# A two-layer gated attention and expert kernel: the work of the first attention and routing reordered half by half, expert rows weighted before they are stored, zeros written in larger pieces

## The chip, the cores and the metric

The kernel runs on 1 core of one Trainium2 chip. The metric is device time in microseconds (us), the median of 3 runs. The core has TensorE (PE in the profile, its weight loads PEld), VectorE (DVE), ScalarE (ACT), GpSimd (POOL) and SyncE (SP), each with its own in-order instruction list, and 16 DMA engines that all of them share.

## The reference, cut to what matters

`x` is 64 batches x 64 tokens x 128 features (4096 tokens); `ctx` has the same shape. Two layers follow each other.

```python
x = x + tanh(g_xattn[0]) * L0_xattn(layernorm(x), ctx)   # pooled, additive attention
x = x + tanh(g_ffn[0])   * L0_ffn(layernorm(x))          # 8 experts, top 2, relu, biases
x = x + tanh(g_xattn[1]) * L1_xattn(layernorm(x), ctx)   # softmax attention, 16 heads of 8
x = x + tanh(g_ffn[1])   * L1_ffn(layernorm(x))          # 8 equal chunks of the sorted slots, gelu

# L0_xattn: queries = xq@Wq+bq; a softmax over the sequence pools them to one row a batch (pooled_q);
# keys = ctx@Wk+bk; the softmax of (keys*pooled_q)@Wka pools the keys (pooled_k);
# out = (((ctx@Wv+bv)*pooled_k)@Wt+bt + queries)@Wp+bp
# L0_ffn: logits = x@W_router+b; softmax over the two largest gives a weight w per token and expert
#   out[token] = sum over its two experts of w * (relu(x@W1[e]+b1[e])@W2[e]+b2[e])
# L1_ffn: the 8192 (token, expert) slots sorted by expert, cut into 8 equal chunks, each through
#   its expert with gelu; rows times their weight, added at their token
```

## The kernel before

**Tiling.** The 4096 tokens are 32 tiles of 128. Four tiles are a chunk (`NC` = 8 chunks, `CHUNK` = 512 tokens), two chunks a pair (`NP` = 4), and four chunks a half (0 or 1). The residual `X` and the normalised `XN` stay in SBUF. The stages are: attention 0 with routing 0 (0 to 268 us), the experts of layer 0 (`experts(0)`, 40 tiles of 256 slots, to 411 us), combining their rows and making query parts for attention 1 (to about 511 us), attention 1 with routing 1 under it (to about 768 us), the experts of layer 1 (32 tiles, to 888 us), and the last combine and output.

**Order in the first stage.** All engines walk through one list written out by hand, `ORDER` (line 349), and each does its part of every step in that order; semaphores count how often a step was done. The steps: `load c` transposes chunk c of `XN` and of the context on PE, ACT copies both out of PSUM, PE makes the pooling logits of the queries. In the before version DVE also normalises a pair at `load` of an even chunk. `logits r a`, `weights r a`, `pool r a`, `heads r a` are the softmax and the pooling of half `a`, for the queries (`r` = 0) or the keys (`r` = 1): DVE shifts, ACT takes exp, DVE weighs, PE transposes, DVE copies into blocks, PE pools with 32 products (`pool_`, line 700), ACT copies, PE projects, DVE reduces per head. `keys a` computes the keys' logits from the pooled queries (64 small products). `values`, `scale`, `attend`, `add` (each a pair of chunks) make the attention's output and add it to `X`. `route p` normalises pair p on DVE, PE transposes it, ACT copies, PE makes the router logits. `choose p` finds the two largest on DVE and PE ranks the tokens within experts (`route_rank`); on ACT it copies the high halves into `pack` (`route_high`, line 1019), which waits until the indirect stores of the chunk two before have landed, since `pack` has two buffers. `rows p` packs high and low fp16 halves and the slot number of each token (`route_pack`) and computes the rows' addresses (`route_rows`). `keyparts p` makes the keys of attention 1 as two fp16 parts, which SP stores to DRAM. `split e` cuts W1 of expert e into two fp16 parts.

**Stores of the rows.** For each chunk GpSimd runs 8 indirect DMAs (`scatter`, line 435): each stores 128 packed rows of 516 bytes in the DRAM table `xs[0]`, sorted by expert. After all of `ORDER` DVE computes the table of tiles (`route_table(0)`), SP writes the experts' tail rows, waits for all stores and loads rows for `experts(0)`.

**Experts.** Per tile PE transposes the rows, multiplies with W1 (three fp16 products) and W2, ACT applies the activation, DVE moves the result to `yrow` (line 1488 and after; for layer 0 it adds b2), and GpSimd stores it with two indirect DMAs. `combine` (line 1513) loads both rows of each token and adds them times `wgt`: 8 operations of 128x128 a chunk.

**Zeros.** `xs[1]` is filled with zeros by SP in 8 DMAs of 2.2 MB, whose source is one row of 516 bytes repeated (lines 527 to 530). Before them SP loads W2; GpSimd loads the W1 blocks.

**After layer 0's experts** ACT clears four mask tiles (`blanked`, 128x8192 fp16 each), one before chunk 0, the others before chunks 1, 2 and 4 of the loop that makes query parts; DVE alternates combine, norm and `parts_of_projection`; SP stores the parts and loads them back in another layout.

## Time and profile before

| | us |
|---|---|
| median of 3 runs | 919.28 (918.03 to 923.72) |
| the profiled execution | 916.63 |
| its span in the trace | 914.9 |
| PE busy / DVE / POOL / ACT | 568.2 / 432.6 / 379.1 / 287.2 |
| mean granted clock of PE, share of full | 0.727 |
| bytes moved | 94.11 MB |

The page's part 2 cuts the span into 40 slices of 22.9 us. Each digit is the busy share in tenths; the clock's digit is in tenths of full speed, so that 5 is 1.2 GHz and 9 nearly always 2.4 GHz.

```
PE   2588789745119999990353575755555302999960
DVE  5764455544402122227873478677675530122217
POOL 5000004456514655664000244435656672566650
PEclk9875767555559999995555578756755555999995
DMA  9999999513332222213324464332204112232218
```

The two runs of nines on PE are the experts. The first eleven to twelve slices are the first stage.

### The profile page before, as it was taken

The page shows a single profiled execution, that of the slowest core. Times are in us where ns is not written, and L with a number is a line of the kernel's source. Part 1 is how long each engine was busy: PE and PEld are TensorE (multiplying, and loading weights), DVE is VectorE, ACT ScalarE, POOL GpSimd, SP SyncE. Part 2 cuts the span into 40 slices and gives each one's busy share as a digit, 9 for nine tenths or more (in the row PEclk, how much of TensorE's full clock was granted, in tenths as well). Part 3 has the DMA queues.
Part 4 walks back from the last instruction along what each step waited for, and adds up shares of the span by engine and source line. Part 5 has one row for each costly group of instructions (what it writes and reads, how often), then busy time and mean ns, then how long its engine had stood idle before and what let it go on. Part 6 is the DMA issues. An engine that isn't in the chain of part 4 may idle for free.

```text
span 914.9 us, 16677 instructions
## 1 busy us (share of the span) xinstructions
PE 568.2 (62%) x4993; PEld 462.6 (51%) x4994; DVE 432.6 (47%) x1456; ACT 287.2 (31%) x459; POOL 379.1 (41%) x430
## 2 busy tenths in 40 slices
PE   2588789745119999990353575755555302999960
PEld 1256566633019999980121354644444201999960
DVE  5764455544402122227873478677675530122217
ACT  1211011121204444443750466645553100323310
POOL 5000004456514655664000244435656672566650
PEclk9875767555559999995555578756755555999995
DMA  9999999513332222213324464332204112232218
GB/s 243 224 149 179 155 146 145 82 48 95 94 99 75 79 75 75 79 53 101 103 70 162 114 160 99 90 87 63 43 16 127 46 46 62 77 82 74 76 46 274
DMA packets 108131, 94.11 MB, mean 103 GB/s; under 512 B 11889, under 2 KB 96498, under 8 KB 108002
## 3 DMA queue, kind: packets, MB, share of 16 engines
q1 hardware_dynamic: 94002, 69.64, 37.2%
q0 software_dynamic: 9840, 21.53, 8.6%
q10 hardware_dynamic: 4224, 2.10, 0.8%
q8 instruction: 38, 0.62, 0.3%
q14 instruction: 27, 0.22, 0.1%
HBM read 46.01 MB, written 47.22 MB: 102 GB/s over the span
## 4 chain that ended last, share of the span: by engine, by line
PE 44%; DVE 21%; DMA 10%; issue 8%; POOL 7%; ACT 5%; SPq 4%; ACTq 0%; POOLq 0%; DVEq 0%
PE PS L659 39%; POOL xs L440 6%; DVE X L1519 3%; DVE work L1185 3%; DMA xs<-pack,adr_i 2%; PE PS L830 2%; DVE stats L1190 2%; DVE XN L1206 2%; DMA q_parts<-w1l 1%; ACT work L1094 1%; DVE work L1572 1%; DMA work<-in_w 1%; SPq L573 1%; DVE nwt L1197 1%; DMA k_parts<-work 1%
## 5 line engine op out<-in xcount | busy, mean ns | idle before, releaser
L440 POOL DMA_INDIRECT xs<-pack,adr_i x128 | 125.4, 980 | 131.1 <-ACT pack L1027 95.9
L659 PE MATMUL PS<-work 128*128 128x36 f16 (+6 forms) x1376 | 114.9, 257 | 74.6 <-DVE work L1185 57.2
L450 POOL DMA_INDIRECT ys<-work x144 | 140.0, 972 | 34.8 <-issue 34.8
L659 PE MATMUL PS<-w,work 128*128 x1152 | 142.5, 277 | 4.3 <-issue 1.6
L659 PEld LDWEIGHTS PS<-w,work 128*128 128x128 f32 x1152 | 134.1, 192 | 9.0 <-issue 7.1
L659 PEld LDWEIGHTS PS<-work 128*128 128x128 f16 (+3 forms) x1376 | 86.6, 135 | 102.4 <-issue 82.9
L472 POOL TENSOR_TENSOR work<-XN,work 128x1024 f16<-128x1024 f32 x32 | 68.2, 2132 | 164.5 <-ACT work L1125 164.3
L1185 DVE TENSOR_TENSOR work<-PS,work 128x128 f32<-128x128 f32 (+4 forms) x130 | 51.1, 415 | 165.1 <-issue 64.6
L659 PE MATMUL PS<-work,w1h 128*128 128x256 f16 x576 | 100.6, 277 | 0.8 <-issue 0.6
L1078 ACT ACTIVATE work<-PS,b 128x256 f32<-128x256 f32 x160 | 62.7, 475 | 100.3 <-PE PS L659 98.2
L659 PE MATMUL PS<-work,w1l 128*128 128x256 f16 x288 | 79.6, 276 | 0.0
L659 PE MATMUL PS<-work,W 128*128 128x512 f32 x60 | 55.6, 1051 | 38.5 <-ACT work L1106 27.8
L830 PE MATMUL PS<-ident,work 128*128 128x128 f16 x288 | 28.9, 225 | 78.1 <-DMA work<-xs 78.1
L830 PEld LDWEIGHTS PS<-ident,work 128*128 128x128 f16 x288 | 22.6, 101 | 80.3 <-issue 75.8
L659 PEld LDWEIGHTS PS<-work,w1h 128*128 x576 | 54.0, 99 | 7.3 <-issue 1.6
L1476 DVE COPY work<-PS 128x512 f16<-128x512 f16 x72 | 30.0, 416 | 58.2 <-PE PS L830 57.9
L1081 ACT ACTIVATE work<-PS 128x1024 f32<-128x1024 f32 x32 | 32.7, 1024 | 71.7 <-PE PS L659 71.6
L1491 DVE COPY work<-PS 128x256 f32<-128x256 f32 x32 | 13.6, 425 | 84.6 <-PE PS L659 84.6
L448 POOL TENSOR_TENSOR turn<-lane 1x1 f32<-1x1 f32 x72 | 13.3, 185 | 96.2 <-DVE work L1185 52.6
L1572 DVE TENSOR_REDUCE work<-PS 128x16 f32<-128x1024 f32 x32 | 39.1, 1222 | 23.3 <-PE PS L659 23.3
L1125 ACT ACTIVATE work<-XN 128x1024 f16<-128x1024 f32 x32 | 33.8, 1057 | 46.2 <-PE PS L659 45.5
L659 PEld LDWEIGHTS PS<-work,W 128*128 128x128 f32 x60 | 15.4, 300 | 54.0 <-issue 34.0
(212 smaller groups left out, 891.7 us busy)
## 6 DMA issues: line engine op xcount, KB each, us to landing
xs<-zrow SPq DMA_DIRECT2D x8, 2193.0 KB, 40.7
work<-xs SPq DMA_DIRECT2D x144, 64.5 KB
work<-ys SPq DMA_DIRECT2D x16, 512.0 KB, 4.3
k_parts<-work SPq DMA_DIRECT2D x24, 128.0 KB
q_parts<-w1l SPq DMA_DIRECT2D x24, 128.0 KB
w<-k_parts SPq DMA_DIRECT2D x8, 384.0 KB
work<-q_parts SPq DMA_DIRECT2D x8, 384.0 KB
work<-k_parts SPq DMA_DIRECT2D x32, 96.0 KB
```

Source lines behind the costliest of these rows:

```text
L440: g.indirect_dma_start(xs[l], bass.IndirectOffsetOnAxis(adr_i[:, k, T:T + 1], 0), pack[:, c % 2, s, k, :], None).then_inc(scat[l][c % 2], 16)
L450: g.indirect_dma_start(ys[l], bass.IndirectOffsetOnAxis(xin[:, q, u, :].bitcast(U32)[:, D:D + 1], 0), yrow[:, q, u, :], None).then_inc(ff[ ...
L472: g.tensor_tensor(p16[:, step % 2, 1, :], pexp[:, step % 2, :], p16[:, step % 2, 0, :], ALU.subtract).then_inc(p_lo, 1)
L659: return t.matmul(o, lhsT, rhs, start=start, stop=stop, skip_group_check=True)
L830: ins = t.transpose(o[:, h, u, :], xin[:, q, u, h * D:(h + 1) * D], ident16[:])
L1078: ins = a.activation(hid[:, v, c, :], PF[:, b * 512 + c * TILE:b * 512 + (c + 1) * TILE], ACT.Relu, bias=b1[:, ds(e * FC + c, 1)], scale=1 ...
L1081: ins = a.activation(hid[:, v, :, :].rearrange("p c n -> p (c n)"), banks(b, 1024), ACT.Gelu, scale=1 / WSCALE)
L1125: a.activation(p16[:, T % 2, 0, :], pexp[:, T % 2, :], ACT.Copy).then_inc(p_hi, 1)
L1185: return v_.tensor_tensor(o, x, y, op)
L1476: v_.tensor_copy(xgT[:, v, :, :].rearrange("p h n -> p (h n)"), PS[:, v, 0:TILE].bitcast(F16))\
L1519: ins = v_.scalar_tensor_tensor(out=X[:, T, :], in0=yc[:, slot, s, k, :], scalar=wgt[:, T, k:k + 1], in1=X[:, T, :], op0=ALU.mult, op1=ALU ...
L1572: v_.tensor_reduce(rmaxq[:, c % 2, s, :], banks(0, 1024).rearrange("p (h k) -> p h k", h=H), AX, ALU.max).then_inc(s_max, 1)
```

## The change

1. `ORDER` is a new list. Half 0 now goes through attention and the first routing steps ahead of most of half 1: the norm of a pair is a step of its own (`norm p`), `split` steps stand later, and a step `table 0` computes the tile table before the last two splits. Semaphore values that counted by formula now come from the list (`NTH`, `LOGITS`). PSUM banks are assigned anew; the router's transposes of layer 0 use one bank instead of two.
2. The weight of a slot is packed into its row (`ROW16` is 260 halves, 520 bytes). `route_weights` runs ahead of the packing. DVE multiplies the expert's output rows with it before they are stored, with two operations a tile (after the bias, with a semaphore between, in layer 0). `combine` is two plain additions over 128x512.
3. The zeros of `xs[1]` come from a zeroed region of SBUF of 8,320 bytes a partition, in 17 DMAs with pieces of 8,320 bytes. GpSimd clears that region first. It lies in `w2`, so W2 is loaded after the fill has landed.
4. SP instead of GpSimd loads the W1 blocks: two before the fill, the others at `split` steps of SP's own walk through `ORDER`, between the stores of key parts.
5. After layer 0's experts ACT clears three of the four masks before the loop, and the fourth before chunk 6.

```diff
-ROW16 = 2 * D + 2
+ROW16 = 2 * D + 4
+ZROWS = 16
+ZPARTS = E * CAP // (P * ZROWS)
+FILLED = 16 * (ZPARTS + 1)
...
-            "load 0/load 1/load 2/load 3/logits 0 0/load 4/weights 0 0/load 5/pool 0 0/split 0/load 6/load 7/heads 0 0/"
-            "logits 0 1/split 1/keys 0/weights 0 1/split 2/pool 0 1/logits 1 0/split 3/weights 1 0/split 4/pool 1 0/"
-            "heads 0 1/split 5/keys 1/split 6/heads 1 0/logits 1 1/values 0/scale 0/attend 0/add 0/values 1/split 7/"
-            "weights 1 1/scale 1/pool 1 1/route 0/attend 1/choose 0/heads 1 1/add 1/rows 0/values 2/scale 2/attend 2/"
-            "values 3/route 1/add 2/choose 1/scale 3/attend 3/rows 1/route 2/add 3/choose 2/keyparts 0/rows 2/route 3/"
-            "keyparts 1/choose 3/keyparts 2/rows 3/keyparts 3").split("/")]
+            "norm 0/load 0/load 1/norm 1/load 2/load 3/logits 0 0/split 0/weights 0 0/pool 0 0/norm 2/heads 0 0/keys 0/"
+            "split 1/load 4/logits 1 0/load 5/weights 1 0/pool 1 0/norm 3/heads 1 0/load 6/values 0/scale 0/load 7/"
+            "attend 0/logits 0 1/add 0/weights 0 1/route 0/values 1/scale 1/pool 0 1/attend 1/choose 0/heads 0 1/add 1/"
+            "rows 0/keys 1/route 1/keyparts 0/logits 1 1/choose 1/weights 1 1/keyparts 1/rows 1/pool 1 1/keyparts 2/"
+            "heads 1 1/values 2/scale 2/split 2/attend 2/add 2/keyparts 3/route 2/values 3/scale 3/split 3/choose 2/"
+            "attend 3/add 3/rows 2/route 3/split 4/choose 3/split 5/rows 3/table 0/split 6/split 7").split("/")]
+        NTH = {s_: sum(o[0] == s_[0] for o in ORDER[:i + 1]) for i, s_ in enumerate(ORDER)}
...
-        V_BANK, A_BANK, V_PREV = (4, 4, 4, 4, 4, 5, 4, 5), (0, 0, 0, 0, 0, 1, 0, 1), (None, 0, 1, 2, 3, None, 4, 5)
+        V_BANK, A_BANK, V_PREV = (4, 4, 4, 4, 5, 5, 5, 5), (0, 0, 0, 0, 1, 1, 1, 1), (None, 0, 1, 2, None, 4, 5, 6)
-        BANK_XT, BANK_LG, BANK_RANK = ((2, 3), (7, 7)), (6, 7), (6, 7)
-        BANK_Q, BANK_K = (2, 5), (4, 5)
+        BANK_XT, BANK_LG, BANK_RANK = (2, 7), (6, 7), (6, 7)
+        BANK_Q, BANK_K = (2, 5), (0, 4)
...
+            g.memset(w2[:, 0:ZROWS * ROW16 // 2], 0.0).then_inc(zero, 1)
...
-            for e in range(2, E):
-                pool.wait_ge(w1_lo[0], e - 1)
-                g.dma_start(w1raw[:, e % 2, :], A["w1_0"][e]).then_inc(w1_in[0][e % 2], 16)
...
+            for e in range(2):
+                sp.dma_start(w1raw[:, e, :], A["w1_0"][e]).then_inc(w1_in[0][e], 16)
+            sp.wait_ge(zero, 2)
+            spread = xs[1][0:E * CAP, :].rearrange("(p a m) n -> p a (m n)", p=P, m=ZROWS)
+            for part in range(ZPARTS):
+                sp.dma_start(spread[:, part, :], zrows).then_inc(filled, 16)
...
+            def w1_first(e):
+                sp.wait_ge(w1_lo[0], e - 1)
+                sp.dma_start(w1raw[:, e % 2, :], A["w1_0"][e]).then_inc(w1_in[0][e % 2], 16)
+            sp.wait_ge(filled, FILLED)
+            sp.dma_start(w2[:].rearrange("p (e c d) -> p e c d", e=E, c=FC),
+                         A["w2_0"].rearrange("e (c p) d -> p e c d", p=P)).then_inc(w2_in, 16)
+            for step, m, _ in ORDER:
+                if step == "split" and m + 2 < E:
+                    w1_first(m + 2)
+                elif step == "keyparts":
+                    for c in (2 * m, 2 * m + 1):
+                        sp.wait_ge(qk_lo, c + 1)
+                        parts_store(1, c, k16[:, c % 2, :, :], qk_out[c % 2])
...
             blanked(kmask[:, 0, :, :, :], k_blank)
+            blanked(qmask[:, 0, :, :, :], q_blank)
+            blanked(kmask[:, 1, :, :, :], k_blank)
             for c in range(NC):
-                if c == 1:
-                    blanked(qmask[:, 0, :, :, :], q_blank)
-                elif c == 2:
-                    blanked(kmask[:, 1, :, :, :], k_blank)
-                elif c == 4:
+                if c == 6:
                     blanked(qmask[:, 1, :, :, :], q_blank)
...
+                v_.tensor_copy(pack.bitcast(F32)[:, u, :, :, D + 1], wgt[:, t, :])
...
                 elif step == "rows":
+                    route_weights(0, m)
                     for c in (2 * m, 2 * m + 1):
                         route_pack(0, c)
                     route_rows(0, m)
-                    route_weights(0, m)
+                elif step == "table":
+                    route_table(0)
...
-                        ins = tt(yrow[:, q, :, :], y, bc(b2b[:, ds(e * D, D)], 1, 2), ALU.add)
-                    else:
-                        ins = v_.tensor_copy(yrow[:, q, :, :], y)
+                        tt(yrow[:, q, :, :], y, bc(b2b[:, ds(e * D, D)], 1, 2), ALU.add).then_inc(f["biased"][0], 1)
+                        dve.wait_ge(f["biased"][0], i * XS_LEAD + q + 1)
+                        y = yrow[:, q, :, :]
+                    for u in range(2):
+                        w = xin[:, q, u, :].bitcast(F32)[:, D + 1:D + 2]
+                        ins = v_.tensor_scalar(yrow[:, q, u, :], y[:, u, :], w, None, ALU.mult)
...
-                for k in range(TOPK):
-                    for s in range(CT_TILES):
-                        T = c * CT_TILES + s
-                        ins = v_.scalar_tensor_tensor(out=X[:, T, :], in0=yc[:, slot, s, k, :],
-                                                      scalar=wgt[:, T, k:k + 1], in1=X[:, T, :],
-                                                      op0=ALU.mult, op1=ALU.add)
-                    if k == 0:
-                        link(ins)
-                ins.then_inc(x_ff[l], 1)
+                x = X[:, tiles(c), :]
+                link(tt(x, x, yc[:, slot, :, 0, :], ALU.add))
+                tt(x, x, yc[:, slot, :, 1, :], ALU.add).then_inc(x_ff[l], 1)
```

## Rows read from the trace of the kernel before

**Rows 1.** The page's part 4, chain that ended last: share of the span by engine.

```profile
PE 44%; DVE 21%; DMA 10%; issue 8%; POOL 7%; ACT 5%; SPq 4%; ACTq 0%; POOLq 0%; DVEq 0%
```

**Rows 2.** Busy time by stretch (start:end, length, busy of each engine, clock, DMA).

```profile
30.00:148.00 118.00, 94.37 (x518) 65.70 (x518) 65.91 (x210) 15.53 (x27) 3.52 (x7) 0.68 1.21 164
148.00:236.00 88.00, 56.97 (x321) 39.37 (x320) 45.69 (x206) 16.18 (x27) 46.51 (x48) 0.60 0.46 83
236.00:268.00 32.00, 0.89 (x3) 0.10 (x1) 7.50 (x24) 1.48 (x3) 15.96 (x16) 0.55 0.45 116
```

**Rows 3.** Timeline of GpSimd, 145 to 262 us (start, us, engine, line, operation, idle).

```profile
147.73 1.05 POOL L440 DMA_INDIRECT xs<-pack,adr_i  x1 [59.75 <-ACT pack L1027]
...
177.53 0.97 POOL L440 DMA_INDIRECT xs<-pack,adr_i  x1 [9.62 <-ACT pack L1027]
...
236.74 0.96 POOL L440 DMA_INDIRECT xs<-pack,adr_i  x1 [11.83 <-ACT pack L1027]
...
256.31 0.97 POOL L440 DMA_INDIRECT xs<-pack,adr_i  x1 [0.30 <-issue]
```

**Rows 4.** Chain of waits, 0 to 275 us: start us, us, what.

```profile
61.78 11.75 DMA work<-in_w
...
78.40 7.05 PE PS L659 x32
...
90.84 3.19 PE PS L659 x64
...
114.28 2.07 PE PS L659 x2
...
262.15 2.31 DMA xs<-work
```

**Rows 5.** TensorE busy, clock and DMA while one chunk's attention ran.

```profile
97.97:103.80 5.83, 5.79 (x26) 0.79 1.22 151
...
136.00:143.46 7.46, 7.46 (x24) 0.50 1.23 144
...
152.55:156.77 4.22, 4.22 (x25) 1.00 1.26 144
...
174.16:181.70 7.54, 7.54 (x25) 0.50 0.07 23
```

**Rows 6.** Timeline of TensorE and VectorE, 45 to 220 us.

```profile
45.55 3.76 PE L659 MATMUL PS<-work,XN 128*128 128x32 f32 x32
...
118.13 1.65 DVE L1190 BATCH_NORM_STATS2 stats<-X 128x6 f32<-128x128 f32 x8
...
122.92 2.14 DVE L1206 TENSOR_SCALAR XN<-X,mv,rstd 128x128 f32<-128x128 f32 x8
...
144.36 0.18 DVE L1362 COPY pack<-id_tok 128x8 uint32<-128x8 uint32 x1
...
182.22 2.14 DVE L1206 TENSOR_SCALAR XN<-X,mv,rstd 128x128 f32<-128x128 f32 x8
...
188.87 0.30 DVE L1185 TENSOR_TENSOR lg<-PS,brb 128x32 f32<-128x32 f32 x2 [3.19 <-PE PS L659]
...
192.11 0.22 DVE L1185 TENSOR_TENSOR sel<-oh 128x64 f16<-128x64 f32 x1
```

**Rows 7.** Timeline after the experts of layer 0, and at the end.

```profile
425.52 5.21 POOL L465 MEMSET w<- 8x6144 f16 x1
...
426.50 4.25 DVE L1197 TENSOR_SCALAR nwt<-mv 128x8 f32<-128x8 f32 x1
...
438.59 7.02 ACT L1094 ACTIVATE work<-zrow 128x8192 f16<-128x8192 f16 x1
...
894.22 17.89 DVE L1519 SCALAR_TENSOR_TENSOR X<-work,wgt,X 128x128 f32<-128x128 f32 x64 [8.91 <-DMA work<-ys]
```

**Rows 8.** Busy time, clock and DMA in one stretch at the end.

```profile
904.00:906.00 2.00, 0.00 (x0) 0.00 (x0) 1.96 (x8) 0.00 (x0) 0.00 (x0) 0.50 1.10 351
```

**Rows 9.** Groups by line, 0 to 268 us: shapes xcount | busy, mean ns.

```profile
L1185 DVE TENSOR_TENSOR work<-work 128x512 f32<-128x512 f32 x8 | 5.5, 692 | 0.3
```

More of the change, by code:

```diff
@@ L73, in sem @@
             return ctx.enter_context(nc.semaphore(name))
-        xs = [nc.dram_tensor(f"xs{l}", [XS_ROWS, ROW16], F16).ap() for l in range(2)]
+        xs = [nc.dram_tensor(f"xs{l}", [XS_ROWS, ROW16 // 2], U32).ap() for l in range(2)]
         ys = [nc.dram_tensor(f"ys{l}", [Y_ROWS, D], F32).ap() for l in range(2)]
@@ L576, in load @@
                 u = c % 2
-                sp.wait_ge(zero, 2)
+                sp.wait_ge(zero, 3)
                 sp.wait_ge(k_blank, u + 1)
@@ L701, in pool_ @@
                 src, w = ((XN, wq), (ctx_tok, wk))[r]
-                pe.wait_ge(soft["blocks"], 2 * r + a + 1)
+                pe.wait_ge(soft["blocks"], NTH["pool", r, a])
                 pe.wait_ge(c_done, 4 * (a + 1))
@@ L1090, in _ @@
             a.activation(mask_bias[:], PS[:, 4, 0:NT], ACT.Copy).then_inc(mask_sb, 1)
-            act.wait_ge(ff["stored"][XS_LEAD - 1], STORED * rounds[0])
+            for q in range(XS_LEAD):
+                act.wait_ge(ff["stored"][q], STORED * rounds[0])
             def blanked(m, s_):
@@ L1216, in split_w1, with first_norm @@
                                         op0=ALU.mult, op1=ALU.subtract).then_inc(w1_lo[l], 1)
-            def load(c):
-                if c % 2:
-                    return
-                dve.wait_ge(x_in[c], 32)
-                dve.wait_ge(x_in[c + 1], 32)
-                norm(pair(c // 2), pair(c // 2).start, xn_done)
-                if c == 0:
+            def first_norm(p):
+                dve.wait_ge(x_in[2 * p], 32)
+                dve.wait_ge(x_in[2 * p + 1], 32)
+                norm(pair(p), pair(p).start, xn_done)
+                if p == 0:
                     dve.wait_ge(w_in, 16 * NW)
@@ L1246, in shift @@
                 if r == 0:
-                    dve.wait_ge(soft["logits"], 4 * (a + 1))
-                    dve.wait_ge(fold_sb, 1)
+                    dve.wait_ge(soft["logits"], LOGITS["load", 4 * a + 3, 4 * a + 3])
+                    dve.wait_ge(fold_in, 3)
                     link(v_.tensor_scalar(sl[:, half], PS[:, 6 + a, :], qb[:, 0:1], None, ALU.add))
                 else:
-                    dve.wait_ge(soft["logits"], NC + a + 1)
+                    dve.wait_ge(soft["logits"], LOGITS["keys", a, a])
                     link(tt(g3, PS[:, 6 + a, :].rearrange("p (g l) -> p g l", l=SEQ),
@@ L1259, in weights @@
                 g_ = slice(a * CB, (a + 1) * CB)
-                dve.wait_ge(soft["exp"], 2 * r + a + 1)
+                dve.wait_ge(soft["exp"], NTH["logits", r, a])
                 link(v_.tensor_reduce(ssum[:, g_], e3, AX, ALU.add))
@@ L1425, in _ @@
             for step, m, a in ORDER:
-                if step == "load":
-                    load(m)
+                if step == "norm":
+                    first_norm(m)
                 elif step == "logits":
@@ L1454, in _ @@
                     route_rows(0, m)
-                    route_weights(0, m)
+                elif step == "table":
+                    route_table(0)
                 for c in (2 * m, 2 * m + 1):
```

73 lines of the change are left out of this document (31 added, 42 removed).

## The prediction

> **What bounds the kernel now.** I read the chain of work that ended last first, by engine [rows 1]: TensorE has 44% of it, VectorE 21%, and DMA, GpSimd and waits the rest, so no single engine sets the time and each stage has its own limit. The change touches mostly the first stage (attention 0 and routing 0), so I then read the busy time by stretch [rows 2]: up to 148 us TensorE is busy for 94 of 118 us at a mean granted clock of 0.68; in the next 88 us it is busy for 57, at 0.60; then for 0.9 of 32. The clock is a mixture of its two levels, 1.2 and 2.4 GHz, and the stretch with more idle time on TensorE has the lower mean.
>
> The timeline of GpSimd says what ends the stage [rows 3]: 64 indirect stores of token rows in four groups of 16, one group per pair of chunks. They begin at 147.7, 177.5 and (the last) 236.7 us, one store each 1.27 us, so 20.5 us a group. A new group cannot be packed before the buffers of the group ahead have landed, so two starts are never much closer than 28 us: 20.5 + 2.4 to land + 3.3 for packing before, about 4.7 after (below). The last store ends at 257.3, the last tail lands at 264.5 [rows 4], the experts' first transposes start at 268.3. While GpSimd stores the first three groups, TensorE does the second half of the values, residuals and logits underneath. One transfer stands in the chain before that: 11.75 us for a block of W1, waited for while the zero fill holds the DMA engines [rows 4].
>
> **Prices for the new order.** From the chain and the timeline: a pool of 32 products 3.8 to 7.05 us [rows 4, 6], I take 5.2, and with copy (0.7) and projection (2.05) 7.95; a 512-column product 2.05 [rows 4]; the 64 products of `keys` 3.2 at the high clock, I take 4.0, and 7.6 for the whole step; attention out of one chunk 4.22 at clock 1.00 and 7.5 at 0.50 [rows 5], I take 6.2, the mean of the eight, plus 0.8 for the add; a load of a chunk is such a product and eight transposes, partly under ScalarE's copies, an estimate of 3.1. VectorE passes over 128x512 take 0.69 [rows 9]: shift 2.1 (three), weights 1.6, heads 2.4 or 1.7, split 1.1, blocks 1.0, keyparts 1.4 a pair. A norm of a pair gives its first half after 5.9 us (118.13 to 122.92, plus half of 2.14); from there to logits 5.5, and 5.8 with one bank instead of two; choosing 3.5 and a hop, 3.8 [rows 6]; ranking 1.3. `rows` took 3.4 from its start to the first store (144.36 to 147.73) [rows 3, 6]; weights first and one more small copy per chunk make 4.0 on VectorE and 4.9 to the store.
>
> **The stage walked through.** The new memset on GpSimd (2,080 columns) delays the norm by some 1.9 us, because a VectorE operation can stand still until a GpSimd memset ends [rows 7]; the fourth load is done at 33.1. Then, in the order list, each step waits for the one before it unless I name a cover (values 5.0 and attention 13.2 are two chunks without the last scale or add, 5.8 and 14.0 with it):
> shift 2.1, split 1.1, weights 1.6, transposes 1.0, blocks 1.0, pool 7.95, heads 2.4, keys 7.6: 57.9. Loads 4 and 5, 6.2 (cover shift, exp and weights of the keys), transposes and blocks 2.0, pool 7.95, load 6 3.1 (covers heads): 77.1. Values 5.0, load 7 3.1, attention 14.0, weights 1.6: 100.8. Norm 5.9, route 5.8, values 5.8, blocks 1.0, pool 7.95: 127.3. Attention 13.2, rank 1.3, rows 4.9: the first store at 146.7, where it was 147.7. Nothing is won by "one half first": TensorE idles at 33 to 38, in `heads`, in the norm of route 0, and half 1's query pooling still lies ahead of `rows 0`.
> After it (from 145.8 on VectorE): norm 5.9, route 5.8, keyparts 3.9 + 1.4, shift 2.1, choose 3.8: 168.7. Weights 1.6, transposes 1.0, keyparts 3.9 + 1.4, rows 4.0: 180.6, so group 1 at 181.5. Blocks 1.0, pool 7.95, keyparts 3.9 + 1.4, heads 1.7: 196.6. Values 5.0, attention 13.2, keyparts 3.9 + 1.4: 220.1. Norm 5.9, route 5.8, values 5.8, split 1.1, choose 3.8, rank 1.3: 243.8. Attention 14.0, rows 4.9: group 2 at 262.7. Its last buffer lands 22.9 us later; ScalarE's `route_high`, exp, weights, packing and rows 4.7: group 3 at 290.3. The norm, route and choose of pair 3 (15.5 us from 261.8) are hidden under those 22.9 us; with no cover they would cost as much.
> The table is now ready 6 us after `rows 3`, under the 20.5 us of stores, where before it came 5 us late behind stores of key parts; so the stage ends 26.6 us after the group's start (31.6 before): 316.9 instead of 268.3, **+48.6 us**. In the second half alone TensorE idles in six places (before rank 1, before pool 1 1, before values 2, in two norms, before rank 2), about 45 us. Before, the same work lay under the stores; now all of values 2 and 3 and attention 2 and 3 lies between group 1 and group 2.
>
> **The other parts.** *Zero fill:* 18 MB, hidden before and after. TensorE no longer waits for W1 (the 11.75 us are already absent from my walk). Before, it moves at about 145 GB/s with the DMA engines always busy [rows 5]; even if larger pieces go no faster, from about 29 us it ends near 155, before `keyparts 0` needs SP (161) and `split 2` its block (about 201). Cost nothing. SP now issues W1 behind the fill and, in order, behind the key parts; the last two blocks are asked for after splits 4 and 5, over 10 us before their use: nothing.
> *Weighted rows:* per tile of the experts VectorE gets two small operations more (0.27 each by the norm's last step [rows 6]); it has time. Only the last tile of a layer shows: +0.65 and +0.2. Routing in layer 1: weights before packing, last pair, +1.0. *Combine:* eight operations per chunk, 17.9 us for eight chunks [rows 7], become two passes of 0.69: 11.2. At the end of the kernel loads (4.2 MB) and stores (2.1 MB) then set the pace, 351 GB/s at most [rows 8], 18 us from 892: **−4** (−6.4 if no limit, −2 as the other end). After layer 0 each pair costs VectorE 11.2 us where it cost 14; the first is still held by the GpSimd memset until about 429.8 [rows 7]; and of the 7.0 us blankings on ScalarE [rows 7] two stood in the chain, now under combine and norm. Key and query parts of chunk 4 leave 8 us sooner: **−8** (−5 to −10).
> Sum: 48.6 + 0.9 + 1.0 − 8 − 4 = +38.5. The profiled execution took 916.6 (span 914.9), so 955.1; it lies 2.7 below the median of the timed runs (919.3), which gives 957.8. I say 956.
>
> **A rule against the row.** The clock is the largest unknown. The profile has 0.68 with TensorE 80% busy and 0.60 with 65% [rows 2]; in my walk it is about 75% and 64% busy. The Trainium skill, page "TensorE: Matmul & The Clock Gate", section "Part 1: The HAM clock gate", says that the throttled state is the default and activity releases it. By that rule alone the new idle gaps would give the low level nearly everywhere, and the sum would be that of the slow rival below; by the row the mixture stays, and the sum is as above.
>
> **Rivals.**
> *TensorE at the high clock in the whole stage* (the other side). Eight attentions 2.0 less each, four pools 1.4, four projections 0.95, keys 4, eight values 1.0, keyparts and routes 1.9 each four times, loads 0.8: −56, so −17 and 899. It decides once three quarters of those 56 us come. Against it: the clock was 0.50 even in attentions with TensorE always busy [rows 5]. 5%.
> *The stores hide the second half:* groups 28 us apart from 147 put the last at 232 and the end at 259, net −20, 897. It needs less than 28 us between `rows 1` and `rows 2`; I count 81, and 60 at the high clock. 4%.
> *Low clock throughout:* attentions +1.3, pools +1.85, routes and loads +0.6, keys +1: +24, 980. 11%.
> *GpSimd sets the experts' pace:* per tile it has one small operation and two indirect stores, about 2.9 us with its gaps, against 3.3 us of TensorE; if both new VectorE operations (0.27) held it up, 3.45, +0.13 for 72 tiles, +9: 965. The Trainium skill, page "SBUF — State Buffer", section "Who interferes with whom", gives the mechanism, an exclusive lock on a shared port pair. The trace agrees for a memset, behind which a 0.17 us operation took 4.25 [rows 7]; but eight scaled copies took 2.14 us without stores beside them (122.92) and also beside them (182.22) [rows 6]. 7%.
> *My forecast,* +38: 73%, own range 932 to 974.
>
> **How the numbers follow.** Time 956. Unknown clock prices −56 to +24; I reach to 45% of the first and most of the second, with the combine's ends: 930 to 978, which leaves out the two fast rivals and the end of the slow one. This kernel can be told from no change at about 1%. Faster by over 1%: the two fast rivals, 0.08 (less a part that falls short, plus a part of mine); within 1% 0.03; slower 0.89.
>
> **What would show it.** Right: first store near 147, second group near 181, third not before 245, the fourth 27 to 29 us later; first experts' transposes at 300 to 330; TensorE idle before ranks 1 and 2 and in the norms; clock 0.55 to 0.65; no wait for W1; from the experts on all stages as long or shorter, the last one by 4 us. Wrong: a third group before 230, or a clock above 0.8 between 150 and 260, or first stores before 125; then the walk has a wait that isn't there.

## The result, and the profile after

The changed kernel takes 954.03 us (median of 10 runs, 945.28 to 957.08) beside 918.66 us (913.88 to 924.54) for the kernel before on the same chip: a ratio of 1.036, interval 1.032 to 1.040. It is slower by 35 us. Its profiled execution took 955.84 us, with a span of 954.1; the prediction said 956.

The chain that ended last, by engine, first (the page of the changed kernel, part 4). It answers to [rows 1]: TensorE has 48% where it had 44%, of a longer span.

```profile
PE 48%; DVE 20%; issue 8%; DMA 8%; POOL 8%; ACT 3%; SPq 3%; ACTq 0%; POOLq 0%; DVEq 0%
```

Busy time by stretch (stretch, length, busy us of PE, PEld, DVE, ACT, POOL, then granted clock, DMA share, GB/s). It answers to [rows 2]: the stretch in which TensorE is hardly needed began at 236 us before, and now there are 23 us of its work left behind that point, at the low level of the clock (0.50, which is 1.2 GHz).

```profile
30.00:148.00 118.00, 90.15 (x459) 63.82 (x458) 56.98 (x210) 14.64 (x25) 2.39 (x3) 0.62 0.44 172
148.00:236.00 88.00, 56.37 (x234) 36.39 (x229) 32.53 (x110) 12.45 (x21) 29.02 (x30) 0.62 0.23 62
236.00:314.00 78.00, 23.21 (x161) 18.88 (x161) 31.29 (x128) 6.77 (x10) 31.17 (x32) 0.50 0.17 53
```

The same view over the whole first stage, up to the experts' first transposes, the kernel before first:

```profile
0.00:268.26 268.26, 163.36 (x887) 111.68 (x889) 135.40 (x519) 38.52 (x65) 79.53 (x109) 0.67 0.85 140
0.00:314.69 314.69, 178.97 (x887) 124.73 (x889) 138.31 (x527) 38.75 (x65) 76.74 (x102) 0.62 0.37 120
```

TensorE runs the same products in both (887 records). The stage is 46.4 us longer: its idle time grew by 31 us (104.9 to 135.7), and the same products took 16 us more, at a lower mean clock. A second trace of each kernel (below) has 33 and 14 us. So about two thirds of the loss are waits and one third slower products.

The starts of the four groups of token stores on GpSimd, against [rows 3]. The second comes no later than before; the third waits 66 us. In the kernel before the third group came at 204.76 us (the last line).

```profile
145.00 1.04 POOL L446 DMA_INDIRECT xs<-pack,adr_i  x1 [120.36 <-ACT pack L1041]
...
176.60 0.97 POOL L446 DMA_INDIRECT xs<-pack,adr_i  x1 [11.08 <-ACT pack L1041]
...
262.72 0.96 POOL L446 DMA_INDIRECT xs<-pack,adr_i  x1 [66.08 <-ACT pack L1041]
...
289.27 0.97 POOL L446 DMA_INDIRECT xs<-pack,adr_i  x1 [6.49 <-ACT pack L1041]
```

```profile
204.76 0.97 POOL L440 DMA_INDIRECT xs<-pack,adr_i  x1 [7.08 <-ACT pack L1027]
```

What fills those 66 us is in the chain of work of the changed kernel (start, us, what). The pooling of the second half's keys (176.71), the values and attention of chunks 4 and 5 (195.85, 205.99), the norm of pair 2 with TensorE idle (218.35 to 224.21), its routing (227.20), and the values and attention of chunks 6 and 7 (240.51, 250.12) stand one behind the other, and only then packing.

```profile
176.71 7.05 PE PS L673 x32
...
195.85 9.29 PE PS L673 x26
...
205.99 11.02 PE PS L673 x28
...
218.35 1.56 DVE stats L1203 x8
...
227.20 5.13 PE PS L673 x18
...
240.51 8.75 PE PS L673 x68
...
250.12 7.55 PE PS L673 x24
```

By stage, from the same marks in each trace (us; the marks are the experts' first transposes, the first load of their results, the first masked copy of scores, and the same two for layer 1):

| stage | before | after | difference | predicted |
|---|---|---|---|---|
| start to the experts' first transposes | 268.3 | 314.7 | +46.4 | +48.6 |
| experts of layer 0 | 147.3 | 149.4 | +2.1 | +0.65 |
| to the first scores of layer 1 | 97.3 | 90.4 | -6.9 | -8 |
| attention and routing of layer 1 | 258.2 | 259.3 | +1.1 | +1.0 |
| experts of layer 1 | 119.1 | 119.3 | +0.1 | +0.2 |
| last combine and stores | 24.7 | 21.0 | -3.7 | -4 |
| sum | 914.9 | 954.1 | +39.2 | +38.5 |

Two timelines of the changed kernel show the last four parts. First the end of the experts and what follows, against [rows 7]: three blankings in one piece (464.12), a combine of a pair in 2.88 us, and the first norm held behind GpSimd's memset once more (473.39, 5.02 us for an operation that takes 0.17 elsewhere).

```profile
464.12 20.87 ACT L1109 ACTIVATE work<-zrow 128x8192 f16<-128x8192 f16 x3 [2.78 <-DMA ys<-work]
...
468.12 2.88 DVE L1198 TENSOR_TENSOR X<-X,work 128x512 f32<-128x512 f32 x4 [3.27 <-DMA work<-ys]
...
473.39 5.02 DVE L1210 TENSOR_SCALAR nwt<-mv 128x8 f32<-128x8 f32 x1
```

Then VectorE in the last 20 us. The eight chunks of combine are no longer one block of 17.89 us: after four of them VectorE waits for each load, 0.29 to 1.02 us (the eighth, not shown, waits 0.70), so transfers set the pace, as predicted.

```profile
937.09 5.95 DVE L1198 TENSOR_TENSOR X<-X,work 128x512 f32<-128x512 f32 x8 [8.84 <-DMA work<-ys]
943.32 1.42 DVE L1198 TENSOR_TENSOR X<-X,work 128x512 f32<-128x512 f32 x2 [0.29 <-DMA work<-ys]
945.34 1.42 DVE L1198 TENSOR_TENSOR X<-X,work 128x512 f32<-128x512 f32 x2 [0.60 <-DMA work<-ys]
947.77 1.42 DVE L1198 TENSOR_TENSOR X<-X,work 128x512 f32<-128x512 f32 x2 [1.02 <-DMA work<-ys]
```

### The profile page after: what moved, and what is told of

The parts are those of the page before. It is cut to its first block, busy times and chain, and to the rows that moved or that the text cites. A ratio compares the mean times of both kernels' runs of the same rounds, so it can differ in the third digit from the quotient of the medians.

```text
span 954.1 us, 16760 instructions
## 1 busy us (share of the span) xinstructions
PE 584.9 (61%) x4993; PEld 475.2 (50%) x4994; DVE 445.7 (47%) x1488; ACT 287.2 (30%) x459; POOL 375.7 (39%) x423
## 4 chain that ended last, share of the span: by engine, by line
PE 48%; DVE 20%; issue 8%; DMA 8%; POOL 8%; ACT 3%; SPq 3%; ACTq 0%; POOLq 0%; DVEq 0%
PE PS L673 44%; POOL xs L446 6%; DMA work<-ys 3%; DVE work L1198 3%; DVE XN L1219 2%; DVE stats L1203 2%; DVE X L1198 2%; PE PS L844 2%; DVE nwt L1210 1%; DMA q_parts<-w1l 1%; DMA xs<-pack,adr_i 1%; DVE work L1582 1%; DVE rtmp L1198 1%; PE PS L762 1%; SPq L587 1%
## 5 line engine op out<-in xcount | busy, mean ns | idle before, releaser
L673 PE MATMUL PS<-work 128*128 128x36 f16 (+5 forms) x1376 | 120.0, 263 | 82.8 <-DVE work L1198 56.5
L673 PEld LDWEIGHTS PS<-work 128*128 128x128 f16 (+3 forms) x1376 | 92.2, 141 | 112.3 <-issue 84.5
L1507 DVE TENSOR_SCALAR work<-PS,work 128x128 f32<-128x128 f32 x64 | 19.5, 347 | 78.8 <-PE PS L673 78.8
```

Source lines behind the costliest of these rows:

```text
L673: return t.matmul(o, lhsT, rhs, start=start, stop=stop, skip_group_check=True)
L1507: ins = v_.tensor_scalar(yrow[:, q, u, :], y[:, u, :], w, None, ALU.mult)
```

## The experiments

The experiments ran in three batches on three chips. The kernel before took 925.9, 918.6 and 930.2 us beside them, so kernels of different batches are compared by their ratios to before, not by their times; stage lengths of traces from two chips carry that difference of up to 1.3% too. A single trace of the first stage also varies by chance: the five traces whose first stage is that of the kernel before, or nearly (before, before once more, zero pieces alone, blanks first alone, weighted rows and blanks first), have the experts' first transposes at 265.5 to 277.5 us. The first batch asks whether the order is the loss; the second takes the other parts one by one; the third puts gains together and repeats the changed kernel.

### The other parts with the old order

```
 ORDER: "norm 0/load 0/load 1/norm 1/load 2/load 3/logits 0 0/norm 2/load 4/weights 0 0/load 5/pool 0 0/split 0/..."
 ...
-V_BANK, A_BANK, V_PREV = (4,4,4,4,5,5,5,5), (0,0,0,0,1,1,1,1), (None,0,1,2,None,4,5,6)
+V_BANK, A_BANK, V_PREV = (4,4,4,4,4,5,4,5), (0,0,0,0,0,1,0,1), (None,0,1,2,3,None,4,5)
-pe.wait_ge(x1_done, NC // 2)
+pe.wait_ge(u_done, NC)
```

> The changed kernel with all its parts (weighted rows, 8 KB zero pieces, W1 on SyncE's queue, blanks first, table in the list) but with the order of before in the first stage: the list interleaves both halves again (the splits two places later, so that W1's transfers are there), and the PSUM banks that went with that order are restored. Theory A, the order of the list makes all of the loss in the first stage: the experts' first transposes come at 252 to 262 us instead of 314.7, because the wait of 11.75 us for W1 [rows 4] is gone and the interleaving fills TensorE's waits; with what the stages behind it measured against before (+2.5, -7.3, +1.1, +0.1, -3.7) the total is 918.7 - 10 + 2 - 7.3 = about 903 us, 895 to 912, below both kernels. Theory B, the loss in the first stage comes from the parts other than the order (the fast zero fill that takes the memory's rate before 85 us, the longer norm, the weighted rows): the transposes stay behind 290 us and the total is 930 us or more.

Measured: 923.97 us against 925.93, ratio 0.995 (0.992 to 0.999). That is 0.041 below the changed kernel's 1.036, some 38 us: the order makes all of the loss, theory A in its sign. Its size was wrong: 903 expected, 924 measured, or 917 if the chip's 7 us are taken off. The starts of the groups of stores in this kernel's timeline of GpSimd say why:

```profile
156.35 1.16 POOL L441 DMA_INDIRECT xs<-pack,adr_i  x1 [128.60 <-ACT pack L1036]
190.06 1.19 POOL L441 DMA_INDIRECT xs<-pack,adr_i  x1 [13.48 <-ACT pack L1036]
219.90 0.97 POOL L441 DMA_INDIRECT xs<-pack,adr_i  x1 [9.05 <-ACT pack L1036]
252.72 0.97 POOL L441 DMA_INDIRECT xs<-pack,adr_i  x1 [12.65 <-ACT pack L1036]
```

There are three gaps of 30 to 34 us between groups and some 31 us behind the last. An earlier first store would not have brought 252 to 262 either: in the four traces with the old order whose first store comes at 147.7 to 149.9 us, the experts' first transposes come at 265.5 to 268.3. The 11.75 us in which a block of W1 was waited for [rows 4] are gone, and nothing came of it. TensorE had worked through them, as its timeline in the kernel before shows, with products from 61.63 to 66.9 and from 67.87 to 73.2 us:

```profile
61.63 4.68 PE L659 MATMUL PS<-work 128*32 128x64 f32 x64 [2.21 <-ACT work L1046]
66.24 0.68 PE L697 MATMUL PS<-ident,work 128*128 128x128 f32 x4
67.87 5.36 PE L659 MATMUL PS<-work,XN 128*128 128x32 f32 x32 [0.95 <-DVE work L1272]
```

And the first store came 8.6 us later than in [rows 3], at a granted clock of 0.56 from 90 to 148 us (before: 0.68). The second batch follows both up.

### The new order alone

```
 the kernel before, with the changed kernel's ORDER, banks and W1 on SyncE's queue;
-            sp.wait_ge(zero, 2)
-            for part in range(ZPARTS):
-                sp.dma_start(spread[:, part, :], zrows).then_inc(filled, 16)
+            sp.wait_ge(zero, 1)
+            for e in range(E):
+                sp.dma_start(xs[1][e * CAP:(e + 1) * CAP, :]..., bc(zrow[:], 1, CAP // P)).then_inc(filled, 16)
 (and without weights in rows, with the weighted combine, blanks between the chunks)
```

> The mirror image: the kernel before with the new list of steps alone (its PSUM banks and the W1 transfers on SyncE's queue go with it); rows without weights, the combine with weights, zero pieces of 516 bytes, W2 loaded early, blanks between the chunks. Theory A: the first stage is as late as in the changed kernel less its longer norm and weighted rows (46.4 - 2 - 1 = +43 us against before), and nothing behind it gives anything back: 918.7 + 43 = about 962 us, 955 to 970, that is longer than the changed kernel. Theory B: the order costs only part, and the zero fill and the weighted rows make the rest: 945 us or less.

Measured: 975.16 us against 925.93, ratio 1.051 (1.045 to 1.057). That is past theory A's range of 955 to 970 (968, in it, with the chip's 7 us taken off). The order alone costs more than the whole change; the other parts pay 1.5 points back. They pay only 0.5 with the old order, so about 10 us of their worth exists in the new order alone. The chain of this kernel names one reason:

```profile
129.81 16.52 SPq L531
146.37 22.80 SPq L533
...
178.03 7.89 DMA k_parts<-work
```

SyncE is held by the zero fill in small pieces (L531, L533) until 169.2 us. The stores of key parts, which the new order wants early, queue up behind it, and the second group of stores starts at 190.5 us, not at 176.6 as in the changed kernel. In the changed kernel, with the large pieces, the same issues end at 50.5 us. So 1.051 is not the price of the list alone: it holds this collision of the small pieces with W1 and the key parts on SyncE's queue.

### The gaps of the new order filled with its own work

```
 elif step == "rnorm": route_norm(0, m)          (was part of "route")
 ... add 0/weights 0 1/pool 0 1/rnorm 0/heads 0 1/route 0/... keyparts 1/choose 1/weights 1 1/pool 1 1/rows 1/
 keyparts 2/... attend 2/add 2/rnorm 2/keyparts 3/route 2/values 3/scale 3/split 3/attend 3/choose 2/...
```

> The changed kernel with its list re-sorted and nothing else: VectorE's routing norm becomes a step of its own (rnorm), and norms, choices and rows stand in the list such that a TensorE step of other work is in front of each wait of TensorE: pool 0 1 ahead of rnorm 0, keyparts 1 ahead of choose 1, pool 1 1 ahead of rows 1, keyparts 3 behind rnorm 2, attend 3 ahead of choose 2. The halves stay one behind the other. Theory A, the loss is TensorE's waiting at routing steps that now have no second half beside them: about 6 + 4 + 5.3 + 5.8 + 3.9 = 25 us of its waits go, total about 929 us, 922 to 938. Theory B, TensorE's own work at the low clock fills the stage (its busy time grows into the gaps, or the waits return at the next step): 945 us or more. Should the granted clock of 30 to 300 us rise above 0.75 with fewer gaps, the total falls below 915.

Measured: 932.33 us against 925.93, ratio 1.008 (1.005 to 1.011), 0.028 below the changed kernel, some 26 us. The experts' first transposes come at 289.8 us, 24.9 earlier; expected were 25. The time is that of theory A, but not all of it is waits. The clock from 90 to 148 us is 0.67 where the changed kernel had 0.50 (from 148 to 236 us it is 0.60, within what the changed kernel's two traces have, 0.62 and 0.56). Over the whole stage, the last line, the same products took 11.3 us less than in the changed kernel and TensorE idled 13.6 us less. So some 14 of the 25 us are waits that went, and 11 are products that ran faster:

```profile
90.00:148.00 58.00, 47.78 (x283) 35.93 (x282) 29.95 (x122) 7.91 (x13) 10.32 (x11) 0.67 0.04 12
148.00:236.00 88.00, 57.47 (x263) 39.33 (x262) 34.84 (x121) 11.07 (x19) 21.06 (x22) 0.60 0.23 59
0.00:289.77 289.77, 167.66 (x887) 117.94 (x889) 138.10 (x527) 39.05 (x65) 76.67 (x102) 0.66 0.40 130
```

### The same gaps filled with products that nobody reads

```
+def spin(bank, n):
+    for _ in range(n): mm(PS[:, bank, :], wv, ctT[:, cols(0)])
 route_transposed(0, c):
+    spin(BANK_XT[0], {0: 3, 2: 1, 4: 4, 6: 4}.get(c, 0))
     pe.wait_ge(rt[l]["xn"], c + 1)
 (and spin(3, 3) ahead of pool 1 1, spin(1, 3) ahead of choose 1 and 2)
```

> The changed kernel with 18 products of 128x128 by 512 added on TensorE, whose result nobody reads, put in front of the waits in which it idles in the first stage: 3, 1, 4 and 4 ahead of the routing transposes of chunks 0, 2, 4, 6, three ahead of the pooling of the second half of the context, three ahead of ranks 1 and 2. Theory A, the granted clock (0.62 from 30 to 300 us) hangs on TensorE's idle stretches there: it rises, the attention chunks of 7.5 us at a granted 0.50 [rows 5] become 4.2 us, and the total falls by 10 to 35 us, to 920 to 944. Theory B, the clock does not follow from these idle stretches: it stays at 0.55 to 0.65 from 30 to 300 us, and the total is 952 to 962, by how far the added products reach past the waits.

Measured: 945.83 us against 925.93, ratio 1.023 (1.017 to 1.028), 0.014 below the changed kernel, some 12 us, though TensorE has 21 products more to do (the edit adds 3+1+4+4 ahead of routing transposes, 3 ahead of a pooling and 3 ahead of each of two ranks; the expectation miscounted them as 18; each makes two records, 929 for 887 in the last line below). The absolute range of theory A missed by 2 us on this chip, which is 7 us slower; its sign holds. The stretches of this kernel:

```profile
90.00:148.00 58.00, 47.24 (x277) 33.78 (x277) 28.44 (x119) 7.76 (x13) 9.77 (x10) 0.71 0.03 11
148.00:236.00 88.00, 66.19 (x283) 40.63 (x281) 33.17 (x111) 10.31 (x19) 21.34 (x22) 0.73 0.23 60
0.00:295.76 295.76, 185.28 (x929) 121.87 (x931) 138.67 (x527) 38.72 (x65) 76.40 (x102) 0.72 0.40 128
```

The granted clock is 0.71 and 0.73 where the changed kernel's was 0.50 and 0.62. Its first transposes came at 295.8, 18.9 us earlier; this trace is of the fastest of the four executions (937.49 us), so it shows more than the median's 12 us. TensorE is busy 6.3 us longer in the stage, with at least 30 us of added products in it (products of that form took 74.8 us where they took 44.7), so its own products took at least 24 us less. In this order, then, the idle stretches cost twice: once themselves, and once through the clock of the work between them. It is no general measure of the clock: from 90 to 148 us TensorE was busy for 81% at 0.71 here, and for 89% at 0.56 in the variant with the old order.

### The kernel before, once more

> The kernel before, unchanged, for a trace from the chip on which the next three run. The timed runs of this kernel lie at 919 us on one chip and at 926 on the other, so expected is 919 to 928; the experts' first transposes are at 268.3 in the trace of before and at 283.4 in that of the interleaved variant, which ran on another chip. If the 15 us between them are the chip or chance of the clock, they come here anywhere from 270 to 283; if they belong to the variant, at 266 to 270.

Measured: 921.39 us, transposes at 270.1. By the expectation's own rule, 270 lies at the edge between its two cases. The trace shows more than the number: the same program, and another clock.

```profile
90.00:148.00 58.00, 49.83 (x224) 37.08 (x224) 24.20 (x77) 4.17 (x8) 0.00 (x0) 0.59 1.25 151
148.00:236.00 88.00, 62.11 (x374) 42.99 (x374) 48.38 (x214) 16.79 (x28) 47.06 (x48) 0.60 0.48 83
```

```profile
154.44 1.05 POOL L440 DMA_INDIRECT xs<-pack,adr_i  x1 [66.10 <-ACT pack L1027]
179.69 0.96 POOL L440 DMA_INDIRECT xs<-pack,adr_i  x1 [4.75 <-ACT pack L1027]
...
238.24 0.97 POOL L440 DMA_INDIRECT xs<-pack,adr_i  x1 [11.20 <-ACT pack L1027]
```

The first store is 6.7 us later than in [rows 3], the last group only 1.5: the groups behind the first take up what the clock loses (the second follows after 25.3 us, not 29.8). That it is the stores' own wait for buffers that does this is argued from these starts, not shown. A single trace's clock is therefore chance to some extent. The interleaved variant's late first store looks like the same thing, larger; one trace of it can't show that.

### Weighted rows, plain combine and blanks first, with all else as before

```
-ROW16 = 2 * D + 2
+ROW16 = 2 * D + 4
+v_.tensor_copy(pack.bitcast(F32)[:, u, :, :, D + 1], wgt[:, t, :])
+ins = v_.tensor_scalar(yrow[:, q, u, :], y[:, u, :], w, None, ALU.mult)
-ins = v_.scalar_tensor_tensor(out=X[:, T, :], in0=yc[:, slot, s, k, :], scalar=wgt[:, T, k:k + 1], ...)
+link(tt(x, x, yc[:, slot, :, 0, :], ALU.add))
+tt(x, x, yc[:, slot, :, 1, :], ALU.add).then_inc(x_ff[l], 1)
 (the blankings ahead of the loop over chunks)
```

> The kernel before with three parts of the change: weighted rows with the plain combine, the blankings ahead of the chunks after layer 0. Its order, W1 and the zero fill stay. Theory A, these parts pay by stage what the traces of the changed kernel show (experts 0 +2.5, scores -7.3, routing 1 +1.1, end -3.7) and cost 1 us of packing in the first stage: ratio to before 0.992, 0.987 to 0.997. Theory B, what they give behind the first stage is given back in it, by the clock as in the interleaved variant: 0.998 or more.

Measured: 908.83 us against 918.56, ratio 0.991 (0.988 to 0.994). Theory A: by stage, 266.6 to the transposes, 148.8 for the experts, 90.0 to the scores and 21.6 at the end, where the trace of before on this chip has 270.1, 147.3, 97.3 and 24.7. The medians differ by 9.7 us: these parts are a gain that the change's order buries.

### Blanks first, alone

```
+blanked(qmask[:, 0, :, :, :], q_blank)
+blanked(kmask[:, 1, :, :, :], k_blank)
 for c in range(NC):
-    if c == 1: blanked(qmask[:, 0, ...]) elif c == 2: blanked(kmask[:, 1, ...]) elif c == 4:
+    if c == 6:
         blanked(qmask[:, 1, :, :, :], q_blank)
```

> The kernel before with nothing but the blankings of layer 1's masks ahead of the chunks. Theory A, of the 7.3 us that the stage between the experts of layer 0 and the first scores lost, the larger part is the two blankings of 7.0 us that no longer stand between copies on ScalarE: the stage takes 92 to 94 us instead of 97.3, ratio 0.995 to 0.998. Theory B, it is the combine on VectorE: 96 to 97.5 us and a ratio within 0.998 to 1.002.

Measured: 926.93 us against 930.16, ratio 0.996 (0.995 to 0.998). The stage takes 94.8 us, in place of 97.3 (97.3 to 97.7 in three other traces that have neither part), between the ranges of the two theories. So the blanks give 2.5 of its 7 us, and the combine, by difference, 4 to 5. The ratio is that of theory A; that the blanks were "the larger part" is wrong.

### Large zero pieces, alone

```
+g.memset(w2[:, 0:ZROWS * ROW16 // 2], 0.0).then_inc(zero, 1)
-for e in range(E):
-    sp.dma_start(xs[1][e * CAP:(e + 1) * CAP, :]..., bc(zrow[:], 1, CAP // P)).then_inc(filled, 16)
+for part in range(ZPARTS):
+    sp.dma_start(spread[:, part, :], zrows).then_inc(filled, 16)
 (W2 loaded behind it)
```

> The kernel before with the zero fill in 8 KB pieces alone, and with it the memset of the source on GpSimd and the load of W2 behind the fill. Theory A, it takes nothing off the path, as predicted ('cost nothing'): the wait of 11.75 us [rows 4] goes, but work on TensorE was under it, and the norm comes 1.6 us later: ratio 1.000 to 1.004. Theory B, the DMA engines' traffic until 163 us was what kept the granted clock up (0.68 for 30 to 148 us in before, 0.62 with the fast fill): the ratio is 1.008 to 1.018, with the clock of 90 to 148 us at 0.5 to 0.6. Theory C, the wait for W1 was on the path: 0.985 to 0.992.

Measured: 920.60 us against 918.56, ratio 1.001 (0.998 to 1.004): theory A. The DMA engines' state in this kernel, after the fill:

```profile
90.00:148.00 58.00, 49.66 (x286) 35.79 (x286) 27.57 (x90) 6.16 (x10) 0.00 (x0) 0.68 0.00 1
```

The engines are idle and the clock is 0.68 all the same. So the missing DMA traffic (theory B) is not what lowered the clock in the changed kernel. Nor does the time fall, so the wait for W1 (theory C) was not on the path, in the old order.

### Small waits filled in the old order

```
 load(c):     if c == 2: spin(4, 3)
 pool_(r, a): spin(2 + a, 1)        ahead of the wait for the blocks
 attended(c): if c % 2 == 0: spin(A_BANK[c], 1)   ahead of the wait for u_done
```

> The interleaved variant (all parts of the change but the order) with 11 dummy products of 128x128 by 512 on TensorE that nobody reads: three in its wait for the second norm (31 to 40 us), one ahead of each pool (waits of 0.95 us), one ahead of each second attention chunk (waits of 1.9 to 1.2 us). Theory A, the low clock (0.56 from 90 to 236 us though TensorE is 80% busy) comes from such small waits: the mean clock of 30 to 236 us rises above 0.70 and the total falls 8 to 20 us below the interleaved variant's, to a ratio of 0.975 to 0.987 against before. Theory B, it does not hang on them: the clock stays at 0.55 to 0.65 and the ratio is 0.995 to 1.006, the added products showing as up to 8 us.

Measured: 907.52 us against 918.56, ratio 0.990 (0.987 to 0.993). The interval reaches down to the range of theory A, the median doesn't; against the interleaved variant's 0.995 it is a gain of 0.5 points (the intervals 0.992 to 0.999 and 0.987 to 0.993 just overlap). The mean clock of 30 to 236 us is 0.67, where the variant without the products had 0.60, and the transposes come at 267.4 instead of 283.4, but the two traces are from two chips and one trace varies as said above. Neither theory holds as written: the clock rises, but less than A asked for. Which of the waits matters stays open.

### Two gains together

```
 rows_blanks with spin() as above
```

> A candidate for a kernel faster than both: the kernel before with weighted rows, the plain combine and blanks first (ratio 0.991 on their own), and the 11 dummy products that nobody reads (which took 0.5 points off the interleaved variant). Theory A, the two gains are of different stages and add up: ratio 0.980 to 0.988. Theory B, the dummies only made up for the chance by which the interleaved variant's profile had a low clock, and give nothing where the clock of 30 to 148 us is at 0.69 already: 0.989 to 0.994. Were the products in the way of the path, it would be above 0.994.

Measured: 919.02 us against 930.16, ratio 0.988 (0.984 to 0.992). This is the fastest by ratio, but its interval holds 0.991, what the weighted rows and blanks gave by themselves, and it reaches over the ranges of both theories. The clock from 90 to 148 us was 0.62 in its trace, no higher than without the products. That the products add anything to this kernel isn't shown; that it is faster than the kernel before, by 1.2%, is.

### The changed kernel, once more

> The changed kernel, unchanged, once more for its trace: how far do its first stage and its clock repeat? In the kernel before two traces gave 268.3 and 270.1 us for the experts' first transposes, with first stores at 147.7 and 154.4. Expected: transposes at 306 to 317, first store at 140 to 147, clock of 90 to 148 us at 0.50 to 0.60. If the clock there is 0.65 or more and the transposes come before 303, the low clock of the changed kernel's trace was chance and no part of the change.

Measured: 959.82 us. The experts' first transposes come at 317.3, just past the expected range, and the groups start as in the first trace, 2 to 3 us later:

```profile
147.24 1.04 POOL L446 DMA_INDIRECT xs<-pack,adr_i  x1 [121.07 <-ACT pack L1041]
179.72 0.97 POOL L446 DMA_INDIRECT xs<-pack,adr_i  x1 [12.26 <-ACT pack L1041]
265.34 0.96 POOL L446 DMA_INDIRECT xs<-pack,adr_i  x1 [65.58 <-ACT pack L1041]
291.85 0.97 POOL L446 DMA_INDIRECT xs<-pack,adr_i  x1 [6.44 <-ACT pack L1041]
```

```profile
90.00:148.00 58.00, 44.31 (x196) 32.58 (x196) 22.52 (x90) 5.41 (x9) 0.77 (x1) 0.50 0.00 1
148.00:236.00 88.00, 59.37 (x259) 39.98 (x258) 33.64 (x123) 12.46 (x21) 30.35 (x32) 0.56 0.23 64
```

The clock from 90 to 148 us is 0.50 in both traces of the changed kernel, and 0.68 and 0.59 in two of the kernel before. With the new order alone it was 0.51; the eight traces with the old order, with whatever other parts, had 0.56 to 0.68. So the low level there belongs to the list of the change; with its gaps filled, by work or by products without use, it was 0.67 and 0.71. And here a late first store is a late last store (+2.2 and +2.6 us): in these two traces nothing behind the first store takes the delay up.

## Why the prediction was right, point by point

**The walk through the first stage** gave +48.6 us and +46.4 was measured. Its starts of the groups were 146.7, 181.5, 262.7 and 290.3; measured 145.0, 176.6, 262.7 and 289.3. The mechanism is the one it named: the second half's values and attention no longer run under the stores of the first three groups. The first batch shows it from both sides, 1.036 with the order and 0.995 without. That the total came within 2 us (956 for 954) is in part luck: errors of 1 to 5 us in the intervals, in the terms of the other parts and in the clock cancelled.

**The rivals of the other side** fell with these starts: the third group came at 262.7, not near 203 as with groups 28 us apart (stores hiding the second half), and not with a high clock. The slow rival came true in part: the clock was 0.50 from 90 to 148 and from 236 to 314 us, but 0.72 and 0.62 in the other stretches.

**Its waits of TensorE,** about 45 us in six places between the first group and the third: TensorE idled for 42.4 of the 118 us from 145 to 263 (busy 75.6), most of it ahead of the first rank (6.8 us), of the pooling (7.7), of the values (3.2), of the norm's transposes (7.2) and of the next rank (5.3). With key parts, pools and an attention moved into some of them, the stage lost 25 us, of which 14 were idle time and 11 the clock that rose with it.

**The clock** was mis-sized, and other errors made up for it. The walk priced an attention chunk at 6.2 us and a pool at 5.2, near the means of before (5.9 and 5.2). In the changed kernel the eight chunks took 6.85 in the mean, six of them 7.4 to 7.5, and three of the four pools took 7.04: 10 us more than in the walk. Between group 1 and group 2 (the second and the third) it counted 81.2 us, and 86.1 were measured. The other two intervals were 3 and 1 us shorter than in the walk. The forecast of 0.55 to 0.65 holds for the mean of the stage (0.62, 0.62 and 0.50 by stretch); "the mixture stays" doesn't hold for 90 to 148 us, which ran at 0.50. The rule that the prediction set against the row has more truth here than I gave it. The Trainium skill, page "TensorE: Matmul & The Clock Gate", section "Part 1: The HAM clock gate", calls the throttled state the default that activity releases; products without use raised the clock from 0.50 to 0.71 from 90 to 148 us in the changed kernel, which agrees. It doesn't cover all: from 250.12 to 257.67 us TensorE was busy for 7.53 of 7.55 us at 0.50, and in the kernel before for all of 136 to 148 us at 0.50.

**"TensorE no longer waits for W1"** was in the walk as an absence and not as a gain, which was right; I then forgot it and expected a gain of 10 us from the interleaved variant. The chain of waits shows what released an instruction last, and 11.75 us of DMA in it [rows 4] are not 11.75 us of idle TensorE. The clean test (zero pieces alone, 1.001, in whose trace that wait is gone) has no gain.

**The zero fill** cost nothing, as predicted, but by a wrong margin. "Even if larger pieces go no faster" it would end near 155, ahead of the need at 161. In the kernel with the new order and small pieces it held SyncE until 169 us and put the second group back by 11 to 14 us (190.5 against 176.6 and 179.7). So at 145 GB/s it would not have been hidden. It was hidden, because the large pieces move nearly three times as fast (below).

**Weighted rows:** +2.1 us for the experts of layer 0, where +0.65 was counted; 148.5 to 149.4 us in the eight traces with them, with either order, 147.1 to 147.5 in the five without. The term was too small by 1.5 us. The prediction let only the last tile show, and that part came out (the last tile's bias, from its start to the mark: 4.45 us before, 5.00 after). But the last tile itself starts 1.6 us later, which builds up over the forty tiles in small steps; what makes these steps isn't settled. The rival of GpSimd setting the experts' pace would have cost 9 us over both layers, where +2.1 and +0.1 were measured; the indirect stores of the experts took 0.97 us each in both kernels. The routing's +1.1 can't be told from chance, since that stage took 258.2 and 261.0 us in two traces of the kernel before.

**After layer 0's experts:** -6.9 for a predicted -8, with blanks at 2.5 and the combine at 4 to 5. The first norm's hold, read as ending at 429.8 in the kernel before, ends at 430.75 in [rows 7]; nothing hangs on that. What the walk missed is a wait: the loads for the last pair of chunks go out only after the combine of the pair ahead of it (493.54 to 496.3 us) and behind stores of query parts, and land 9.5 us later. The chain has it:

```profile
496.90 1.66 SPq L576
498.61 9.48 DMA work<-ys
508.11 0.70 DVE X L1198
```

A faster combine asks for its data sooner than they can be loaded.

**The end:** -3.7 for -4, set by transfers.

## What to carry to other kernels

When two halves of a batch share a chain of engines, ask what runs under the last engine's fixed work (here 20 us of stores per group). An order that gets the first half out early is worth nothing if the first result comes no sooner, and it bares all of the second half. Price such an order by walking the list engine by engine; it gave the stage within 2.2 us here, with errors that partly cancelled and with the clock as the one large unknown. Waits cost more than themselves where the clock falls with them: a third of this stage's loss was the same products at a lower clock. A transfer on the chain of waits is a gain only if the engine behind it was idle meanwhile.

## What the runs showed of the hardware that I had not expected

The zero fill of 18 MB in HBM: before, in pieces of 516 bytes, 144 to 151 GB/s with the DMA engines always busy [rows 5]. In pieces of 8,320 bytes the page of the changed kernel has this rate in the first 90 us (part 2, GB/s in 40 slices of 24 us):

```profile
GB/s 234 410 416 113 1 1 69 71 61 39 6 67 87 60 79 77 78 75 66 108 78 99 162 136 119 87 93 90 59 32 114 45 46 56 71 80 73 80 52 269
```

That is 410 to 416 GB/s in the second and third slice, all traffic together, 2.8 times as much, with the DMA engines' busy share from 30 to 90 us at 0.86 where it had been 1.20.

The granted clock of the same program differs between executions in the same stretch (0.68 and 0.59 from 90 to 148 us), and the first store came 6.7 us later at the lower one. And a few products without use can make a kernel faster though they add work: 1.036 to 1.023 in the changed kernel. In the two kernels with the old order the same isn't shown (0.995 to 0.990 and 0.991 to 0.988, with intervals that overlap).
